# Order of TensorE's work within an attention unit: five runs of one kind in place of seven

## Chip, cores and metric

The kernel runs on one core of one Trainium2 chip. The metric is device time in microseconds (us), as the median of three runs; a profiled execution of the same kernel gives the rows. Engines are called by the profile's short names: PE is TensorE (PEld its weight loads), DVE is VectorE, ACT is ScalarE, POOL is GpSimd, SP is SyncE.

## The reference, cut to what matters

A block of cross attention over 4 batches (256 query tokens, 512 context tokens, width 128, 16 heads of 64), then a feed-forward layer with 8 experts of which two are chosen for each token.

```python
lat, ctx = layer_norm(layernorm(x)), layer_norm(context)
q = heads(lat @ Wq); k, v = heads(split(ctx @ Wkv))
k = apply_rope(k, cos, sin)
attn = clip(einsum('bhnd,bhsd->bhns', q, k) * DHEAD ** -0.5, -11, 11)
out = einsum('bhns,bhsd->bhnd', softmax(attn), v)
x = x + (out.reshape(b, n, INNER) @ Wo + bo)

logits = einsum('th,eh->te', layernorm(x), router_w)   # top 2 of 8, softmax over the two
hmid = gelu(einsum('th,efh->etf', h, w1) + b1)
x = x + einsum('eth,te->th', einsum('etf,ehf->eth', hmid, w2) + b2, combine)
```

## The kernel before, in words

**Units.** The attention is cut into 16 units, n = 0 to 15: batch b = n // 4 and a group of four heads, s = n % 4. Each engine has its own program, written out by hand, and engines meet only at semaphores. Each of PE, ACT and DVE has a function `slot(n)` (L518, L757, L1042) that lists its work in the stretch of unit n; this order is fixed, so an instruction that waits holds back everything behind it on its engine.

**PE in a unit.** Seven runs of one kind follow each other in `slot(n)` of PE: the first half of the scores of unit n (`scores(n, 0)`, L421: 32 small matmuls, four heads at a time on 32 rows each, for two of the four tiles of keys), the keys of unit n + 1 (`keys`, L387: 6 matmuls 128x512), attention weights times values for the first pair of heads of unit n - 1 (`weigh(n - 1, 0)`, L437: 16 matmuls; below this is called PV), `scores(n, 1)`, the queries of unit n + 1 (`queries`, L399: 6 matmuls 128x256), `weigh(n - 1, 1)`, and the values of unit n + 1 (`values`, L409: 12 matmuls 128x256). In units with s = 3 and s = 0 the sums of the softmax follow (`sums`, L450, 16 matmuls for two units). Matmuls of projections use a value split in two parts, `three` (L376, its lines are L378 to L380).

**What else PE does in a unit.** In the first three units of a batch the reciprocals of the sums of the batch before are spread over partitions (`spread(b - 1, k)`, L463; k = 0, 1 in s = 1, k = 2, 3 in s = 2); in s = 3 the batch before is projected (`project`, L476). Units 3 and 4 turn rows of the later context (`turn_more(3)`, `turn_more(4)`, L484), units 13, 14 and 15 hold the three parts of routing the first half of the tokens (`route(0, ...)`, L496). Before the change these stand behind `scores(n, 1)`.

**The rest of a unit.** ACT exponentiates the scores out of PSUM in four pieces (`exps`, L722; L729) and copies queries, attention output and values out of PSUM (`queries_out` L710, `take` L732, `values_out` L715). DVE clips each piece (`clip`, L935; L938) and rotates the keys of unit n + 1 in between (`rotate_cos` L916, `rotate_sin` L922, `rotate_sum` L928); the order is clip, cos, clip, sin, sum, clip, clip. At the end of its slot DVE does what is left over: the split of the next batch's operands (`split`, L895, in s = 2), normalisation of context rows (L886, in units 2 and 3, for `turn_more(3)` and `turn_more(4)`), `w12_lo` (L1022) in units 4, 5, 7 and 8, statistics and normalisation for the router in units 11 and 12. At the start of a slot with s = 1 it does `reciprocals(b - 1)` (L940), which the first `spread` waits for. POOL adds the exponentials of a half of the scores as soon as its two clips are done (`add_tiles`, L1203), and the two halves after that (`add_rounds`, L1208).

**PSUM banks.** Scores take banks 0 to 3, keys banks 6 and 7, queries bank 6, the values of the two halves banks 7 and 6, PV bank 4, sums, spreads and projections bank 5. So values of the second half wait until the queries are out of bank 6 (`q_done`), queries wait until the keys are out of banks 6 and 7 (`k_taken`, after `rotate_sin`), and the next keys wait for both values (`v_done`).

**After the units** comes the feed-forward layer: `up` (L609), weighing on DVE (L1138), `down` (L625). Its first `up` waits for `route(0, "split")` of DVE (L987), which stands in DVE's program behind the last clip and three small copies (L1127 to L1130).

Of the kernel before, what the change touches and what calls it, by code (L numbers as in the profile page):

```python
# [133 lines left out]
def build(nc, x, ctx_in, cos_t, sin_t, vecs, wk, wq, wv, wo, bo, router_t, w1_t, b1_t, w2_t, b2, consts, out):  # L134
    stack = ExitStack()
    with stack:
# [105 lines left out]
        PV_B, SUM_B, KEY_P, QUERY_B, VALUE_B = 4, 5, 3, 6, (7, 6)  # L242
# [130 lines left out]
        def _(pe):  # L373
# [13 lines left out]
            def keys(n):  # L387
                b, g = divmod(n, G)
                if g == 0:
                    pe.wait_ge(split_done, b + 1)  # L390
                after(pe, v_done, 2 * n if n > 1 else 0)
                after(pe, k_taken, n)
                for half in range(2):
                    at = (2 * g + half) * P
                    ins = three(ps[KEY_P][:, half, :], w_split[:, WK_HI + at:WK_HI + at + P],
                                w_split[:, WK_LO + at:WK_LO + at + P], c_parts[:, b % 2, 0, :], c_parts[:, b % 2, 1, :])
                ins.then_inc(k_filled, 1)
# [11 lines left out]
            def values(n, half, to=VALUE_B):  # L409
                b, g = divmod(n, G)  # L410
                w = GH * DH
                if half and n:
                    pe.wait_ge(q_done, n + 1)
# [23 lines left out]
            def weigh(n, pair):  # L437
                pe.wait_ge(v_done, 2 * n + 2)
                pe.wait_ge(clip_done, 4 * n + 2 + pair + 1)
                if pair == 0:  # L440
                    after(pe, pv_taken, n)
                for kt in range(KT):
                    for odd in range(2):
                        h = 2 * pair + odd
                        ins = mm(bank(PV_B)[DH * odd:DH * odd + DH, pair * NQ:(pair + 1) * NQ],  # L445
                                 v_sb[:, n % 2, kt, h * DH:(h + 1) * DH], e_at(n, kt // 2)[:, h, kt % 2, :],
                                 start=(kt == 0), stop=(kt == KT - 1))
                ins.then_inc(pv_done, 1)
# [35 lines left out]
            def turn_more(i):  # L484
# [4 lines left out]
                elif i < 3:  # L489
                    pe.wait_ge(affine, i)  # L490
                else:
                    pe.wait_ge(k_taken, TURN_UNIT[i] + 2)
# [25 lines left out]
            def slot(n):  # L518
# [5 lines left out]
                if more and n:  # L524
                    if n == ROUTE_UNIT[3]:
                        pe.wait_ge(hT_done, 1)
                    keys(n + 1)
                if s == 2 and b:
                    spread(b - 1, 2)
                if s == 3 and b:  # L530
                    project(b - 1)
                if n:
                    weigh(n - 1, 0)
                if s == 1 and b:
                    spread(b - 1, 0)
                scores(n, 1)
                for i in range(3, len(MORE)):
                    if n == TURN_UNIT[i]:
                        turn_more(i)
                if n in ROUTE_UNIT[2:]:  # L540
                    pe.wait_ge(k_taken, n + 2)
                    route(0, ROUTE_UNIT.index(n) - 2)
                if n == UNITS - 1:
                    pe.wait_ge(v_done, 2 * UNITS)
                    route(0, 2)
                if more:
                    queries(n + 1)
                if n:
                    weigh(n - 1, 1)
                if s == 1 and b:  # L550
                    spread(b - 1, 1)
                if s == 2 and b:
                    spread(b - 1, 3)
                if more:
                    if n + 1 == TURN_UNIT[3] + 1 or n + 1 == TURN_UNIT[4] + 1:
                        pe.wait_ge(affine, TURN_UNIT.index(n) + 1)
                    if n == ROUTE_UNIT[2]:
                        pe.wait_ge(hT_done, 1)
                    if n == ROUTE_UNIT[3]:
                        pe.wait_ge(logits_taken, 1)  # L560
                    values(n + 1, 0)
                    values(n + 1, 1)
                if n == 1:
# [94 lines left out]
            weigh(UNITS - 1, 0)  # L658
            weigh(UNITS - 1, 1)
# [28 lines left out]
        def _(act):  # L688
# [21 lines left out]
            def queries_out(n, at=QUERY_B):  # L710
                act.wait_ge(q_filled, n + 1)
                after(act, scores_done, 2 * n - 2)
                copy(flat(q_sb[:, n % 2, :, :]), bank(at)).then_inc(q_done, 1)
# [43 lines left out]
            def slot(n):  # L757
# [3 lines left out]
                exps(n, 0, 1)  # L761
                if n in W_HI_UNIT:
                    w12_hi(W_HI_UNIT.index(n))
                if s == 2 and b + 1 < B:
# [7 lines left out]
                    context_hi(b + 1)  # L772
                exps(n, 1, 0)
                exps(n, 1, 1)
                if n in TURN_UNIT[3:]:
                    affine_more(TURN_UNIT.index(n))
                if n == UNITS - 1:
                    route(0, 2)
                if more:
                    queries_out(n + 1)  # L780
                if n:
                    take(n - 1)
# [33 lines left out]
            queries_out(0, FIRST_QUERY_B)  # L816
# [51 lines left out]
        def _(dve):  # L868
# [65 lines left out]

            def clip(n, r, i):  # L935
# [106 lines left out]
            def slot(n):  # L1042
                b, s = divmod(n, G)
                more = n + 1 < UNITS
                if s == 1 and b:
# [11 lines left out]
                if more and n:  # L1057
                    rotate_sin(n + 1)
                    rotate_sum(n + 1)
                if s == 1 and b:  # L1060
                    scale(b - 1, 0)
                if s == 2 and b:
                    scale(b - 1, 2)
                if s == 3 and b:
                    residual(b - 1)
                clip(n, 1, 0)
# [24 lines left out]
                if n == ROUTE_UNIT[2]:  # L1091
                    route(0, "turned")
                if n == ROUTE_UNIT[3]:
                    route(0, "logits")
# [198 lines left out]
```

## Time and profile before

| | |
|---|---|
| median of 3 runs | 325.59 us (324.58 to 326.58) |
| the profiled execution | 326.25 us, of which the span of the profile is 324.5 us |
| busy in the span | PE 292.8 us (90%), DVE 237.7 (73%), POOL 176.8 (54%), ACT 157.1 (48%) |
| granted clock of PE, mean over the span | 0.98 |
| chain of waits, shares of the span | PE 49%, DVE 22%, issue 12%, ACT 5%, POOL 5% |
| units 0 to 15 on PE | from 17.7 to 244.8 us of the span |

The page of the profile shows the whole execution; the rows further down come from views of stretches of it. In a row of the timeline the first number is the start in the span, the second the duration until the last instruction of the row ends, both in us; a row with xN merges N instructions of one line. Matmuls overlap, so the time that a run takes is read from its start to the start of the next run.

### The profile page before, as it was taken

The page shows a single profiled execution, that of the slowest core. Times are in us where ns is not written, and L with a number is a line of the kernel's source. Part 1 is how long each engine was busy: PE and PEld are TensorE (multiplying, and loading weights), DVE is VectorE, ACT ScalarE, POOL GpSimd, SP SyncE. Part 2 cuts the span into 40 slices and gives each one's busy share as a digit, 9 for nine tenths or more (in the row PEclk, how much of TensorE's full clock was granted, in tenths as well). Part 3 has the DMA queues.
Part 4 walks back from the last instruction along what each step waited for, and adds up shares of the span by engine and source line. Part 5 has one row for each costly group of instructions (what it writes and reads, how often), then busy time and mean ns, then how long its engine had stood idle before and what let it go on. Part 6 is the DMA issues. An engine that isn't in the chain of part 4 may idle for free.

```text
span 324.5 us, 6268 instructions
## 1 busy us (share of the span) xinstructions
PE 292.8 (90%) x2522; PEld 214.6 (66%) x2522; DVE 237.7 (73%) x374; ACT 157.1 (48%) x224; POOL 176.8 (54%) x99
## 2 busy tenths in 40 slices
PE   7768988899999699999987999889893999989995
PEld 7656666576676486767767767667671578756673
DVE  5868969999788964689696459967758194874443
ACT  2646555446456505463461245344532453657763
POOL 2217996563666523662663176364726074768772
PEclk9999999999999979999995999999999899999999
DMA  7950000000002000000000000000000000000101
GB/s 218 343 183 1 2 2 0 3 2 0 2 10 121 2 1 2 1 2 2 0 3 8 2 0 2 2 0 3 2 0 0 2 0 0 3 1 0 34 0 32
DMA packets 7500, 8.05 MB, mean 25 GB/s; under 512 B 912, under 2 KB 6432, under 8 KB 7216
## 3 DMA queue, kind: packets, MB, share of 16 engines
q1 hardware_dynamic: 7472, 7.66, 7.6%
q8 instruction: 20, 0.33, 0.4%
q14 instruction: 8, 0.07, 0.1%
HBM read 7.13 MB, written 0.52 MB: 24 GB/s over the span
## 4 chain that ended last, share of the span: by engine, by line
PE 49%; DVE 22%; issue 12%; ACT 5%; POOL 5%; SPq 4%; DMA 1%; POOLq 0%; DVEq 0%; ACTq 0%
PE ps L432 11%; PE ps L445 9%; PE ps L378 6%; PE ps L379 5%; PE ps L380 5%; PE ps L480 4%; DVE e_buf L938 3%; ACT e_buf L729 3%; DVE c_parts L906 3%; DVE rope_s L925 2%; DVE k_rot L919 2%; SPq L356 2%; PE ps L459 2%; DVE cT_all L886 2%; PE ps L636 2%
## 5 line engine op out<-in xcount | busy, mean ns | idle before, releaser
L1203 POOL TENSOR_TENSOR half_sum<-e_buf 128x1024 f32<-128x1024 f32 x32 | 79.9, 2497 | 103.0 <-DVE e_buf L938 102.9
L729 ACT ACTIVATE e_buf<-ps 128x1024 f32<-128x1024 f32 x64 | 62.1, 1022 | 95.6 <-PE ps L432 95.6
L938 DVE TENSOR_SCALAR e_buf<-e_buf 128x1024 f32<-128x1024 f32 x64 | 47.0, 750 | 33.4 <-ACT e_buf L729 33.2
L432 PE MATMUL ps<-q_sb,k_rot 32*128 32x256 f32 x1024 | 64.3, 387 | 2.6 <-ACT e_buf L729 2.6
L445 PE MATMUL ps<-e_buf,v_sb 128*64 128x256 f32 x512 | 62.2, 386 | 0.0
L432 PEld LDWEIGHTS ps<-q_sb,k_rot 32*128 32x128 f32 x1024 | 49.3, 184 | 14.3 <-issue 7.8
L1251 POOL TENSOR_TENSOR w_split<-e_buf,w_split 128x512 fp32r<-128x512 f32 x31 | 40.0, 1298 | 24.1 <-ACT w_split L837 20.4
L445 PEld LDWEIGHTS ps<-e_buf,v_sb 128*64 128x64 f32 x512 | 34.0, 137 | 20.8 <-issue 4.1
L1138 DVE TENSOR_TENSOR e_buf<-e_buf,ps 128x512 f32<-128x512 f32 x32 | 21.4, 685 | 24.4 <-ACT e_buf L831 15.3
L1208 POOL TENSOR_TENSOR key_sum<-half_sum 128x1024 f32<-128x1024 f32 x16 | 38.4, 2398 | 1.2
L831 ACT ACTIVATE e_buf<-ps,b_sb 128x512 f32<-128x512 f32 x32 | 22.0, 687 | 19.3 <-PE ps L380 19.3
L932 DVE TENSOR_TENSOR k_rot<-k_rot,rope_s 128x512 f32<-128x512 f32 x16 | 24.9, 1559 | 1.7
L719 ACT COPY v_sb<-ps 128x512 f32<-128x512 f32 x32 | 18.8, 587 | 13.2 <-PE ps L380 11.3
L837 ACT CAST w_split<-e_buf 128x512 fp32r<-128x512 f32 x32 | 19.7, 614 | 10.4 <-DVE e_buf L1138 10.4
L919 DVE TENSOR_TENSOR k_rot<-ps,cos_sb 128x1024 f32<-128x1024 f32 x16 | 19.5, 1217 | 6.5 <-PE ps L380 6.5
L378 PE MATMUL ps<-w_split,c_parts 128*128 128x256 f32 x64 | 19.3, 301 | 4.2 <-POOL w_split L1219 1.2
L378 PE MATMUL ps<-c_parts,w_split 128*128 128x512 f32 x32 | 15.3, 477 | 6.7 <-DVE c_parts L906 5.8
L925 DVE TENSOR_TENSOR rope_s<-ps,sin_sb 128x1024 f32<-128x1024 f32 x16 | 19.4, 1215 | 0.0
L378 PE MATMUL ps<-w_split,w_ffn 128*128 128x512 f32 x32 | 13.8, 433 | 6.1 <-DVE w_split L987 5.5
L379 PE MATMUL ps<-w_split,c_parts 128*128 128x256 f32 x64 | 18.0, 282 | 0.0
L380 PE MATMUL ps<-w_split,c_parts 128*128 128x256 f32 x64 | 18.0, 281 | 0.0
L480 PEld LDWEIGHTS ps<-wo_sb,o_scaled 128*128 128x128 f32 x128 | 17.1, 215 | 0.8 <-issue 0.3
(118 smaller groups left out, 494.7 us busy)
## 6 DMA issues: line engine op xcount, KB each, us to landing
w_ffn_raw<-w_t SPq DMA_DIRECT2D x2, 1024.0 KB, 6.1
cT_all<-ctx_in SPq DMA_DIRECT2D x1, 768.0 KB, 8.4
e_buf<-wk SPq DMA_DIRECT2D x1, 512.0 KB, 4.3
e_buf<-wq SPq DMA_DIRECT2D x1, 512.0 KB, 5.2
e_buf<-wv SPq DMA_DIRECT2D x1, 512.0 KB, 6.5
o_sb<-consts SPq DMA_DIRECT2D x1, 512.0 KB
wo_sb<-wo SPq DMA_DIRECT2D x1, 512.0 KB
x_all<-x SPq DMA_DIRECT2D x1, 384.0 KB, 9.3
```

Source lines behind the costliest of these rows:

```text
L378: mm(dst, w, m, start=start, stop=False)
L379: mm(dst, w_lo, m, start=False, stop=False)
L380: return mm(dst, w, m_lo, start=False, stop=stop)
L432: ins = mm(bank(h)[:, (kt % 2) * NQ:(kt % 2 + 1) * NQ], k_rot[rows, n % 2, half, kt * P:(kt + 1) * P], q_sb[rows, n % 2, half, :], start=( ...
L445: ins = mm(bank(PV_B)[DH * odd:DH * odd + DH, pair * NQ:(pair + 1) * NQ], v_sb[:, n % 2, kt, h * DH:(h + 1) * DH], e_at(n, kt // 2)[:, h, ...
L480: ins = mm(bank(SUM_B)[:, t * D:(t + 1) * D], o_scaled[:, pair, t * P:(t + 1) * P], wo_sb[:, pair, :], start=(pair == 0), stop=(pair == PA ...
L729: nc.scalar.activation(e_at(n, r)[:, 2 * i:2 * i + 2, :, :].rearrange("p h k q -> p (h k q)"), flat(ps[i][:, :, :]), ACT.Exp, scale=SCALE) ...
L919: v.tensor_tensor(k_rot[:, n % 2, :, :], ps[KEY_P][:, :, :], cos_sb[:].unsqueeze(1).to_broadcast([P, 2, NK]), ALU.mult).then_inc(k_cos, 1)
L938: v.tensor_scalar(e, e, E_MIN, E_MAX, ALU.max, ALU.min).then_inc(clip_done, 1)
L1203: nc.gpsimd.tensor_tensor(half_sum[:, r, :, :], e[:, :, 0, :], e[:, :, 1, :], ALU.add).then_inc(half_done, 1)
L1208: nc.gpsimd.tensor_tensor(flat(key_sum[:, n % 3, :, :]), flat(half_sum[:, 0, :, :]), flat(half_sum[:, 1, :, :]), ALU.add).then_inc(ksum_do ...
L1251: nc.gpsimd.tensor_tensor(mid_lo[:, n % BUF, :], mid[:, n % BUF, :], mid_hi[:, n % BUF, :].bitcast(F32), ALU.subtract).then_inc(mid_lo_don ...
```

## The change

The order of PE becomes: `scores(n, 0)`, `keys(n + 1)`, PV of both pairs of unit n - 1, `scores(n, 1)`, then queries and values of unit n + 1 in one run. `spread` 0 and 2 stand ahead of PV, `spread` 1 and 3 behind the values. In units 3, 4, 13 and 14 (`between`) the turn or the router's part stands right behind `scores(n, 0)`, then PV, then the keys. The values' second half goes to bank 4, PV's own, so it waits for `take` (`pv_taken`) and no longer for the queries. The queries are copied out by DVE in place of ACT, behind the rotation and ahead of the last two clips; ACT's `take` stands ahead of its last two exponentials. DVE's `scale` of s = 1 and 2 stands ahead of `rotate_sum`. DVE's "turned" and "logits" of the router move from the end of slots 13 and 14 to their start.

```diff
-        PV_B, SUM_B, KEY_P, QUERY_B, VALUE_B = 4, 5, 3, 6, (7, 6)
+        PV_B, SUM_B, KEY_P, QUERY_B, VALUE_B = 4, 5, 3, 6, (7, 4)
...
             def keys(n):
-                after(pe, v_done, 2 * n if n > 1 else 0)
+                after(pe, v_done, 2 * n - 1 if n > 1 else 0)
...
             def values(n, half, to=VALUE_B):
                 if half and n:
-                    pe.wait_ge(q_done, n + 1)
+                    after(pe, pv_taken, n - 1)
...
-            def weigh(n, pair):
-                pe.wait_ge(v_done, 2 * n + 2)
-                pe.wait_ge(clip_done, 4 * n + 2 + pair + 1)
-                if pair == 0:
-                    after(pe, pv_taken, n)
+            def weigh(n):
+                pe.wait_ge(v_done, min(2 * n + 4, 2 * UNITS))
+                after(pe, pv_taken, n)
+                for pair in range(2):
+                    pe.wait_ge(clip_done, 4 * n + 2 + pair + 1)
...
             def turn_more(i):
-                    pe.wait_ge(k_taken, TURN_UNIT[i] + 2)
+                    pe.wait_ge(v_done, 2 * TURN_UNIT[i] + 1)
```

`slot(n)` of PE:

```diff
                 scores(n, 0)
-                if more and n:
-                    if n == ROUTE_UNIT[3]:
-                        pe.wait_ge(hT_done, 1)
-                    keys(n + 1)
-                if s == 2 and b:
-                    spread(b - 1, 2)
-                if s == 3 and b:
-                    project(b - 1)
-                if n:
-                    weigh(n - 1, 0)
-                if s == 1 and b:
-                    spread(b - 1, 0)
-                scores(n, 1)
-                for i in range(3, len(MORE)):
-                    if n == TURN_UNIT[i]:
-                        turn_more(i)
+                between = n in TURN_UNIT[3:] + ROUTE_UNIT[2:4] and more
+                if n in TURN_UNIT[3:]:
+                    turn_more(TURN_UNIT.index(n))
                 if n in ROUTE_UNIT[2:]:
-                    pe.wait_ge(k_taken, n + 2)
+                    pe.wait_ge(v_done, 2 * n + 1)
                     route(0, ROUTE_UNIT.index(n) - 2)
-                if n == UNITS - 1:
-                    pe.wait_ge(v_done, 2 * UNITS)
-                    route(0, 2)
-                if more:
-                    queries(n + 1)
-                if n:
-                    weigh(n - 1, 1)
-                if s == 1 and b:
-                    spread(b - 1, 1)
-                if s == 2 and b:
-                    spread(b - 1, 3)
-                if more:
-                    if n + 1 == TURN_UNIT[3] + 1 or n + 1 == TURN_UNIT[4] + 1:
+                if between:
+                    weigh(n - 1)
+                    if n in TURN_UNIT[3:]:
                         pe.wait_ge(affine, TURN_UNIT.index(n) + 1)
                     if n == ROUTE_UNIT[2]:
                         pe.wait_ge(hT_done, 1)
                     if n == ROUTE_UNIT[3]:
                         pe.wait_ge(logits_taken, 1)
+                if more and n:
+                    keys(n + 1)
+                if s in (1, 2) and b:
+                    spread(b - 1, 2 * (s - 1))
+                if s == 3 and b:
+                    project(b - 1)
+                if n and not between:
+                    weigh(n - 1)
+                scores(n, 1)
+                if n == UNITS - 1:
+                    route(0, 2)
+                if more:
+                    queries(n + 1)
                     values(n + 1, 0)
                     values(n + 1, 1)
+                if s in (1, 2) and b:
+                    spread(b - 1, 2 * (s - 1) + 1)
```

`slot(n)` of ACT:

```diff
                 exps(n, 0, 1)
+                if n in TURN_UNIT[3:]:
+                    affine_more(TURN_UNIT.index(n))
...
+                if n:
+                    take(n - 1)
                 exps(n, 1, 0)
                 exps(n, 1, 1)
-                if n in TURN_UNIT[3:]:
-                    affine_more(TURN_UNIT.index(n))
...
-                if more:
-                    queries_out(n + 1)
-                if n:
-                    take(n - 1)
```

DVE, the new function and `slot(n)`:

```diff
+            def queries_out(n):
+                dve.wait_ge(q_filled, n + 1)
+                dve.wait_ge(q_done, n)
+                after(dve, scores_done, 2 * n - 2)
+                v.tensor_copy(flat(q_sb[:, n % 2, :, :]), bank(QUERY_B)).then_inc(q_done, 1)
...
+                if n == ROUTE_UNIT[2]:
+                    route(0, "turned")
+                if n == ROUTE_UNIT[3]:
+                    route(0, "logits")
...
                     rotate_sin(n + 1)
+                if s in (1, 2) and b:
+                    scale(b - 1, 2 * (s - 1))
+                if more and n:
                     rotate_sum(n + 1)
-                if s == 1 and b:
-                    scale(b - 1, 0)
-                if s == 2 and b:
-                    scale(b - 1, 2)
                 if s == 3 and b:
                     residual(b - 1)
+                if more:
+                    queries_out(n + 1)
                 clip(n, 1, 0)
                 clip(n, 1, 1)
```

At the end of the program `weigh(UNITS - 1, 0)` and `weigh(UNITS - 1, 1)` become one call.

## Rows read from the trace of the kernel before

**Rows 1.** Windows of three units: start:end, length, busy time by engine, PEclk.
```profile
55.27:69.88 14.61, 13.27 (x142) 9.34 (x141) 14.51 (x15) 7.73 (x11) 8.82 (x4) 1.00 0.01 2
69.88:83.03 13.15, 13.15 (x145) 9.34 (x141) 11.27 (x12) 7.71 (x10) 7.67 (x4) 1.00 0.00 1
129.44:142.18 12.74, 12.74 (x141) 8.92 (x137) 8.26 (x9) 7.05 (x9) 7.80 (x4) 1.00 0.01 2
```

**Rows 2.** Waits by engine, line and releaser: total, times, longest.
```profile
PE ps L378 <- DVE c_parts L906: 5.8, 3, 2.8
PE ps L378 <- DVE w_split L987: 5.5, 1, 5.5
PE ps L384 <- DVE rope_s L925: 2.2, 2, 1.2
PE ps L378 <- DVE rope_s L925: 1.9, 3, 0.9
PE ps L378 <- DVE xT_all L983: 1.2, 1, 1.2
PE ps L378 <- DVE logits L991: 0.9, 1, 0.9
```

**Rows 3.** Timeline of PE in unit 8, starts of its runs, and PV after the units.
```profile
132.96 1.95 PE L445 MATMUL ps<-e_buf,v_sb 128*64 128x256 f32 x16
134.84 2.01 PE L432 MATMUL ps<-q_sb,k_rot 32*128 32x256 f32 x32
136.78 0.39 PE L378 MATMUL ps<-x_parts,w_split 128*128 128x256 f32 x1
137.68 1.95 PE L445 MATMUL ps<-e_buf,v_sb 128*64 128x256 f32 x16
139.56 0.38 PE L378 MATMUL ps<-w_split,c_parts 128*128 128x256 f32 x1
139.78 0.28 PE L379 MATMUL ps<-w_split,c_parts 128*128 128x256 f32 x1
139.90 0.28 PE L380 MATMUL ps<-w_split,c_parts 128*128 128x256 f32 x1
...
253.22 3.76 PE L445 MATMUL ps<-e_buf,v_sb 128*64 128x256 f32 x32
```

**Rows 4.** Timeline of POOL, units 8 and 9.
```profile
139.88 3.28 POOL L1203 TENSOR_TENSOR half_sum<-e_buf 128x1024 f32<-128x1024 f32 x1 [2.44 <-DVE e_buf L938]
143.24 2.38 POOL L1208 TENSOR_TENSOR key_sum<-half_sum 128x1024 f32<-128x1024 f32 x1
```

**Rows 5.** Timeline of DVE, units 8 and 9, and one copy of unit 13.
```profile
133.19 1.22 DVE L919 TENSOR_TENSOR k_rot<-ps,cos_sb 128x1024 f32<-128x1024 f32 x1
...
134.92 1.22 DVE L925 TENSOR_TENSOR rope_s<-ps,sin_sb 128x1024 f32<-128x1024 f32 x1
...
139.73 1.21 DVE L1026 TENSOR_TENSOR w_ffn<-w_ffn_raw,w_ffn 128x1024 fp32r<-128x1024 f32 x1
142.32 1.76 DVE L942 RECIPROCAL recip<-ps 128x256 f32<-128x256 f32 x1 [1.38 <-PE ps L459]
144.11 1.67 DVE L944 CAST recip_hi<-recip 128x256 fp32r<-128x256 f32 x1
145.81 0.48 DVE L946 SCALAR_TENSOR_TENSOR recip_parts<-recip_hi,sel_sum_minus,recip 128x256 fp32r<-128x256 f32 x1
...
215.24 0.68 DVE L983 COPY xT_all<-ps 128x512 f32<-128x512 f32 x1
```

**Rows 6.** Timeline of DVE, the normalisations at the end of slots 2 and 3.
```profile
57.30 3.18 DVE L886 TENSOR_SCALAR cT_all<-cT_all,mv,rstd 128x128 f32<-128x128 f32 x4
...
67.55 5.36 DVE L886 TENSOR_SCALAR cT_all<-cT_all,mv,rstd 128x128 f32<-128x128 f32 x4
```

**Rows 7.** Windows behind the two long waits of units 7 and 11, columns as in rows 1.
```profile
113.51:116.60 3.09, 3.09 (x8) 2.52 (x9) 0.67 (x2) 0.13 (x1) 0.00 (x0) 0.50 0.00 0
172.18:178.30 6.12, 6.12 (x22) 5.55 (x23) 3.60 (x5) 0.00 (x0) 1.25 (x1) 0.50 0.05 11
```

More of the change, by code:

```diff
@@ L435, in scores @@
                 ins.then_inc(scores_done, 1)
-            def weigh(n, pair):
-                pe.wait_ge(v_done, 2 * n + 2)
-                pe.wait_ge(clip_done, 4 * n + 2 + pair + 1)
-                if pair == 0:
-                    after(pe, pv_taken, n)
[L442 to L448, printed above, removed]
+            def weigh(n):
[3 more added lines that the diff above has]
+                    pe.wait_ge(clip_done, 4 * n + 2 + pair + 1)
+                    for kt in range(KT):
+                        for odd in range(2):
+                            h = 2 * pair + odd
+                            ins = mm(bank(PV_B)[DH * odd:DH * odd + DH, pair * NQ:(pair + 1) * NQ],
+                                     v_sb[:, n % 2, kt, h * DH:(h + 1) * DH], e_at(n, kt // 2)[:, h, kt % 2, :],
+                                     start=(kt == 0), stop=(kt == KT - 1))
+                    ins.then_inc(pv_done, 1)
             def sums(n):
@@ L657, in _ @@
             up(1)
-            weigh(UNITS - 1, 0)
-            weigh(UNITS - 1, 1)
+            weigh(UNITS - 1)
             pe.wait_ge(b2_done, 1)
@@ L708, in affine_more, with first_queries_out @@
                             2 if rows == "c" else 0).then_inc(affine, 1)
[L710 to L713, printed above, removed]
+            def first_queries_out():
+                act.wait_ge(q_filled, 1)
+                copy(flat(q_sb[:, 0, :, :]), bank(FIRST_QUERY_B)).then_inc(q_done, 1)
             def values_out(n, half, at=VALUE_B):
@@ L815, in _ @@
             weight_hi(2)
-            queries_out(0, FIRST_QUERY_B)
+            first_queries_out()
             values_out(0, 0, FIRST_VALUE_B)
@@ L1090, in slot @@
                     route(0, "norm")
-                if n == ROUTE_UNIT[2]:
-                    route(0, "turned")
                 if n == ROUTE_UNIT[3]:
-                    route(0, "logits")
                     route(0, "choose")
```

## The prediction, made before the changed kernel was run

> **What bounds the kernel now.** I read the windows unit by unit first, then the table of waits, then the timelines of PE, DVE and POOL side by side. In the windows the reader is to see that PE is busy for all of an ordinary unit (12.74 of 12.74 us) and for all of unit 4, while DVE, ACT and POOL are not [rows 1]. So between 17.7 and 244.8 us PE sets the pace, and what PE waits for adds to the time. In the table of waits the reader is to see that these waits are few, and that DVE stands behind them: 5.8 us for the split operands of the next batch (nearly all of it in units 7 and 11), 5.5 us ahead of the first `up`, and some 6 us of short ones [rows 2]. In the timelines the question is how late DVE and POOL are when PE arrives, because the change moves PE's waits as well as its runs.
>
> **The change part by part.**
>
> *Two boundaries fewer.* In a run of three-part matmuls a step takes 0.12 us, but the first step of the values takes 0.22, and the six queries take 0.90 us in place of 0.72 [rows 3]: about 0.2 us of such a run is its two ends. 16 matmuls of PV take 1.88 us from start to start; 32 in one run last only 1.81 more than 16 (3.76 less 1.95), so a run of PV has about 0.07 of ends, and both pairs take 3.69 [rows 3]. Joining queries and values and joining PV saves 0.27 us in a unit. An ordinary unit falls from 12.74 to 12.47. In 14 units: -3.8 us.
>
> Scores, keys and PV keep their neighbours otherwise, so nothing else of PE's own work changes. No DMA is moved, and POOL's program stays as it is. The Trainium skill, "TensorEngine Tiling (Array Packing)", section Key Properties, says that a change of tiling mode drains the engine; "TensorE: Matmul & The Clock Gate", Phases on the wall clock, puts a drain at about 128 cycles, 0.053 us at 2.4 GHz. By these two pages the saving would be an estimated 28 x 0.053 = 1.5 us in place of 3.8, and the forecast 2.3 us higher; I take the rows.
>
> *Waits that the new order hides.* Queries now come a whole PV run later, so in ordinary units they don't wait for the rotation of the keys; the turn and the router's parts leave that place too. The four kinds of short waits add up to 6.2 us [rows 2]; 0.3 of them lie in unit 1, whose end is set by POOL's normalisation of rows, so I count -5.9. The wait of unit 0's values for the queries also goes, but unit 1 then waits longer on POOL: nothing; if POOL were earlier, at most another 1 us of gain.
>
> *Second scores later.* In unit 8 the second scores start 5.40 us into the unit; after the change 3.52 (scores and keys) + 3.69 (PV) = 7.21 [rows 1, 3]. Their exponentials and clips follow. Before, the last clip is over 3.1 us behind the end of the second scores, where POOL starts (139.88, [rows 4]), so 10.4 us into a unit of 12.74. After: 9.15 + about 3.0 = 12.1 of 12.47. DVE's copy of the queries (0.68 by the nearest row, a copy of the same shape out of PSUM [rows 5]) falls into the wait for the exponentials. In an ordinary unit this is hidden: exponentials are done at 11.2, queries copied at 10.9, rotated keys there at about 10.3, and the next scores start at 12.47 (11.48 without sums). But everything that DVE and POOL do *behind* the last clip now starts 0.4 us before the unit's end in place of 2.3. POOL's two adds (3.28 and 2.38, [rows 4]) run until 4.5 into the next unit. While POOL adds, a DVE instruction on SBUF alone doesn't get through: the cast of the reciprocals takes 1.67 us, until 0.16 behind the end of POOL's add [rows 4, 5], and four rows of 128x128 take 5.36 us [rows 6]. So PE finds the following not ready.
>
> *New waits at the head of five units.*
> - Unit 3: `turn_more(3)` now stands behind the first scores, 1.94 us into the unit. The rows that it turns are normalised at the end of DVE's slot 2, until 57.30 + 3.18 = 60.48, which is 5.21 into unit 3 [rows 1, 6]: a wait of 3.3 even if nothing moves. DVE's tail of slot 2 comes 0.65 later (the copy) and PE 1.0 earlier: 4.9.
> - Unit 4: the same for `turn_more(4)`, ready at 72.91, 3.0 into the unit: 1.1 if nothing moves [rows 1, 6]. But in unit 3 the keys now come behind turn and PV, so rotation, copy and clips are late: last clip 0.85 into unit 4, normalised (5.36) at 6.2: 4.2.
> - Units 5 and 9: the first `spread` (3.5 into the unit) needs the reciprocals. Before they are ready 4.1 into unit 9 (146.29), and PE wants them at 5.4; the new place alone costs 0.6. With DVE's weight split (1.21) behind the late clips and both cast and last step stuck behind POOL's two adds they are ready at 7.15 and 6.65: 3.65 and 3.15.
> - Unit 13: the router's turn needs four rows normalised at the end of slot 12: -0.4 + 5.36 = 5.0 into the unit, where PE comes at 1.94: 3.05. At the least 0.
>
> Sum 18.95, at the least 5.6.
>
> *Rotation in units 3, 4, 13, 14.* Keys come directly ahead of the second scores there. From cos to the end of sin DVE takes 2.95 us [rows 5], the second scores 1.94: queries wait 1.1 in units 3 and 4, 0.7 in 13 and 14, where `spread` lies between: +3.6. In 13 and 14 the copied queries are 0.35 and 0.4 late for the next scores: +0.75.
>
> *Split.* In units 6 and 10 DVE's split comes behind the late clips and POOL's adds: its end moves by some 0.8, and PE arrives 0.1 to 0.4 earlier. The waits of units 7 and 11 grow from 2.8 each to 3.7 and 4.1: +2.2 (between 0 and 3).
>
> *Tail.* In unit 15 second scores stand behind all of PV, so the last clips come one PV later, 1.88, and DVE's copies and `route(0, "split")` with them. PE already waits 5.5 us there [rows 2], so all of it shows: +1.9.
>
> *Clock.* Behind the waits of 2.8 us in units 7 and 11 the granted clock was 0.50, the 1.2 GHz level, for 3.1 and 6.1 us of work [rows 7]. Half of that is lost: 1.5 to 3.0 us a time. All five new waits are longer than 2.8. I take 1.5 each, as behind unit 7: +7.5 (0 if none falls, 15 by unit 11).
>
> **The sum.** -3.8 - 5.9 + 18.95 + 3.6 + 0.75 + 2.2 + 1.9 + 7.5 = +25.2 us on the profiled execution's 326.25, so 351.45. The median of the runs shown is 0.66 lower: 350.8.
>
> **The rivals.**
> - *Heads wait, but nothing drifts* (DVE and POOL catch up within a unit, waits are too short for the clock): -3.8 - 5.9 + 5.6 + 3.6 + 1.9 = +1.4, so 327; with half of the drift about 334. For it: in ordinary units PE leaves DVE 4.5 us idle [rows 1]. Against: POOL's adds can't start before the last clip, and they block DVE just there.
> - *Faster.* One mechanism: a boundary costs more than the stream of matmuls shows. It decides where the saving is more than the floors: with 5.6 + 3.6 + 1.9 = 11.1 against 5.9 of waits that go, 14 units must save over 5.2 us, 0.37 each. At 0.8 us each (11.2 us): 326.25 - 11.2 - 5.9 + 11.1 = 320.3, 319.6 on the median. Against: ends of 0.2 and 0.07 in the rows, and the head of unit 3, which needs rows that DVE demonstrably has 3.3 us later.
> - *The clock falls as behind unit 11 each time*: 7.5 us more, 358, and with waits of units 7 and 11 longer too over 362.
> - *The switch isn't what the ends cost* (the saving of 3.8 doesn't come): 354.6, inside the forecast's range.
>
> **How the numbers follow.** Forecast (338 to 362, the last rival's 354.6 and part of the slow clock with it) 0.68; no drift or half of it (327 to 338) 0.18; over 362 0.08; faster or about 320 to 326 0.06. Likeliest 350.8. For 8 in 10 the range reaches into the second case, of which it leaves out 0.05: 329 to 362. About 1% is what a measurement can tell from no change here: faster by more (below 322.3) 0.05; within 1% (to 328.8) 0.07; slower 0.88.
>
> **What would show it.** Right: PE's waits in the table name DVE's normalisation (L886) in units 3, 4 and 13 and the last step of the reciprocals (L946) in units 5 and 9, 3 to 5 us each, with a clock of 0.50 behind them; the ordinary units take 12.5; the wait ahead of the first `up` is about 7.4. Wrong: units 3 and 4 no longer than before, reciprocals ready 3.5 into units 5 and 9, clips over well before the unit's end, or ordinary units well below 12.4.

## The result, and the profile after

The changed kernel takes 357.52 us (median of 4 runs, 356.28 to 358.24); the kernel before, run beside it, takes 326.08 (324.58 to 327.88). The ratio is 1.096 (95% interval 1.089 to 1.102): 31 us slower. The forecast was 350.8 with a range of 329 to 362. The profiled execution's span is 355.5 us against 324.5.

The page of after (span, busy time of PE, its row in 40 slices, its clock in the same slices):

```profile
span 355.5 us, 6253 instructions
...
PE 300.3 (84%) x2522; PEld 221.2 (62%) x2522; DVE 254.3 (72%) x389; ACT 147.4 (41%) x209; POOL 176.8 (50%) x99
...
PE   6769697685869978997999599888997399999995
...
PEclk9989879698998998999699899989999699999999
```

PE does the same work in 7.5 us more of busy time (292.8 before), and its share of the span falls from 90% to 84%. So the loss has two parts: PE stands idle, and some of its work runs slower. The waits of after, PE alone (total, times, longest):

```profile
PE ps L384 <- DVE cT_all L876: 13.2, 4, 4.5
PE ps L378 <- DVE c_parts L896: 8.6, 2, 4.6
PE ps L474 <- DVE recip_parts L942: 6.8, 2, 3.5
PE ps L378 <- DVE w_split L983: 6.7, 1, 6.7
PE ps L378 <- DVE rope_s L915: 4.0, 4, 1.1
```

L876, L942, L896, L983 and L915 are L886, L946, L906, L987 and L925 of before. Against [rows 2], three of the four waits for normalised rows (L876; 11.8 of the 13.2 us, in units 3, 4 and 13; the fourth lies ahead of unit 0) and those for the last step of the reciprocals (L942) are new, the wait for the split (L896) is half as long again, and the waits for "turned" (L983 of before, a copy to `xT_all`) and "logits" are gone. Windows of after: the first three units, then units 3, 4, 5, 8 and 9, then short stretches behind waits (columns as in [rows 1], PEclk is the last but two):

```profile
17.66:58.41 40.75, 34.85 (x334) 26.29 (x333) 32.04 (x72) 18.55 (x25) 26.06 (x14) 0.87 0.07 25
...
58.41:79.53 21.12, 15.48 (x141) 10.50 (x140) 13.34 (x15) 7.36 (x10) 7.51 (x3) 0.84 0.00 1
79.53:99.62 20.09, 14.84 (x145) 10.20 (x141) 12.96 (x14) 7.35 (x9) 7.11 (x3) 0.92 0.00 1
99.62:116.93 17.31, 13.79 (x128) 9.88 (x124) 14.37 (x16) 5.89 (x8) 8.01 (x3) 0.90 0.00 1
...
150.41:162.81 12.40, 12.40 (x140) 8.96 (x136) 9.86 (x10) 6.37 (x8) 7.67 (x3) 1.00 0.01 3
162.81:181.09 18.28, 14.99 (x129) 10.47 (x125) 14.15 (x16) 4.97 (x7) 7.98 (x3) 0.81 0.00 1
...
64.95:69.00 4.05, 4.05 (x18) 2.42 (x20) 0.54 (x1) 0.78 (x1) 0.00 (x0) 0.50 0.02 4
...
169.69:175.00 5.31, 5.31 (x24) 3.15 (x26) 5.31 (x7) 0.00 (x0) 2.35 (x1) 0.50 0.00 0
```

Unit 8, an ordinary one, is 0.34 us shorter than in [rows 1] and PE is busy for all of it: there the change does what its order says. Units 3 and 4 grow by 6.5 and 6.9 us against [rows 1], units 5, 9 and 13 by 4.9, 5.7 and 3.4. The timeline of PE in after at the heads of these units, and ahead of the first `up`:

```profile
64.95 1.11 PE L384 MATMUL ps<-ident,cT_all 128*128 128x128 f32 x4 [4.53 <-DVE cT_all L876]
65.99 5.55 PE L446 MATMUL ps<-e_buf,v_sb 128*64 128x256 f32 x32
...
85.68 0.66 PE L384 MATMUL ps<-ident,cT_all 128*128 128x128 f32 x4 [4.14 <-DVE cT_all L876]
86.27 5.36 PE L446 MATMUL ps<-e_buf,v_sb 128*64 128x256 f32 x32
...
106.72 0.47 PE L474 MATMUL ps<-recip_parts,sel_head 128*128 128x256 f32 x2 [3.52 <-DVE recip_parts L942]
107.13 5.36 PE L446 MATMUL ps<-e_buf,v_sb 128*64 128x256 f32 x32
...
169.69 0.77 PE L474 MATMUL ps<-recip_parts,sel_head 128*128 128x256 f32 x2 [3.29 <-DVE recip_parts L942]
170.39 6.25 PE L446 MATMUL ps<-e_buf,v_sb 128*64 128x256 f32 x32
...
232.66 0.63 PE L384 MATMUL ps<-ident,cT_all 128*128 128x128 f32 x4 [3.10 <-DVE cT_all L876]
...
281.06 0.77 PE L378 MATMUL ps<-w_split,w_ffn 128*128 128x512 f32 x1 [6.67 <-DVE w_split L983]
```

In the brackets is the wait; the next row shows its second price. PV of both pairs, 3.76 us in [rows 3], takes 5.36 to 6.25 behind each wait, because the granted clock is at its lower level of 1.2 GHz for part or all of it. Why the data are late stands on DVE and POOL. DVE in after, end of slots 2 and 3 and start of slot 5:

```profile
61.76 3.13 DVE L876 TENSOR_SCALAR cT_all<-cT_all,mv,rstd 128x128 f32<-128x128 f32 x4
...
79.13 1.28 DVE L934 TENSOR_SCALAR e_buf<-e_buf 128x1024 f32<-128x1024 f32 x2
80.33 5.30 DVE L876 TENSOR_SCALAR cT_all<-cT_all,mv,rstd 128x128 f32<-128x128 f32 x4
...
101.55 1.74 DVE L938 RECIPROCAL recip<-ps 128x256 f32<-128x256 f32 x1
103.33 0.69 DVE L940 CAST recip_hi<-recip 128x256 fp32r<-128x256 f32 x1
104.06 2.52 DVE L942 SCALAR_TENSOR_TENSOR recip_parts<-recip_hi,sel_sum_minus,recip 128x256 fp32r<-128x256 f32 x1
```

POOL in after, its adds at the same places:

```profile
58.83 2.46 POOL L1201 TENSOR_TENSOR half_sum<-e_buf 128x1024 f32<-128x1024 f32 x1 [4.15 <-DVE e_buf L934]
61.37 2.67 POOL L1206 TENSOR_TENSOR key_sum<-half_sum 128x1024 f32<-128x1024 f32 x1
...
80.49 2.38 POOL L1201 TENSOR_TENSOR half_sum<-e_buf 128x1024 f32<-128x1024 f32 x1 [3.03 <-DVE e_buf L934]
82.95 2.34 POOL L1206 TENSOR_TENSOR key_sum<-half_sum 128x1024 f32<-128x1024 f32 x1
...
100.57 3.30 POOL L1201 TENSOR_TENSOR half_sum<-e_buf 128x1024 f32<-128x1024 f32 x1 [3.03 <-DVE e_buf L934]
103.95 2.35 POOL L1206 TENSOR_TENSOR key_sum<-half_sum 128x1024 f32<-128x1024 f32 x1
```

Unit 4 starts at 79.53. Its head is a chain: the last two clips of unit 3 end at 80.41, POOL's two adds start on them and end at 85.29, DVE's normalisation stands beside the adds and ends 0.34 us behind them, and PE's turn follows. Of the four rows of that normalisation two take 2.37 and 2.50 us and end 0.08 behind an add each, the other two take 0.34 each. In unit 5 the cast passes between the two adds (0.69, where [rows 5] have 1.67), and the last step of the reciprocals, 0.48 us in [rows 5], takes 2.52 and ends 0.28 behind the second add.

### The profile page after: what moved, and what is told of

It is laid out like the page before. It is cut to its first block, busy times and chain, and to the rows that moved or that the text cites. A ratio compares the mean times of both kernels' runs of the same rounds, so it can differ in the third digit from the quotient of the medians.

```text
span 355.5 us, 6253 instructions
## 1 busy us (share of the span) xinstructions
PE 300.3 (84%) x2522; PEld 221.2 (62%) x2522; DVE 254.3 (72%) x389; ACT 147.4 (41%) x209; POOL 176.8 (50%) x99
## 4 chain that ended last, share of the span: by engine, by line
PE 47%; DVE 26%; issue 12%; POOL 4%; ACT 4%; SPq 4%; DMA 1%; POOLq 0%; DVEq 0%; ACTq 0%
PE ps L446 14%; PE ps L432 9%; PE ps L378 5%; DVE e_buf L934 4%; DVE cT_all L876 4%; PE ps L380 4%; PE ps L379 4%; PE ps L481 3%; DVE rope_s L915 3%; ACT e_buf L721 2%; DVE c_parts L896 2%; SPq L356 2%; PE ps L630 1%; DVE recip_parts L942 1%; PE ps L384 1%
## 5 line engine op out<-in xcount | busy, mean ns | idle before, releaser
L432 PE MATMUL ps<-q_sb,k_rot 32*128 32x256 f32 x1024 | 67.5, 402 | 3.8 <-ACT e_buf L721 3.3
L446 PE MATMUL ps<-e_buf,v_sb 128*64 128x256 f32 x512 | 68.8, 429 | 0.0
L432 PEld LDWEIGHTS ps<-q_sb,k_rot 32*128 32x128 f32 x1024 | 51.7, 193 | 16.5 <-issue 8.3
L934 DVE TENSOR_SCALAR e_buf<-e_buf 128x1024 f32<-128x1024 f32 x64 | 51.2, 820 | 10.0 <-ACT e_buf L721 10.0
L446 PEld LDWEIGHTS ps<-e_buf,v_sb 128*64 128x64 f32 x512 | 39.9, 155 | 25.3 <-issue 11.5
L730 ACT COPY o_sb<-ps 128x512 f32<-128x512 f32 x16 | 9.4, 586 | 91.3 <-PE ps L446 79.1
L929 DVE COPY q_sb<-ps 128x512 f32<-128x512 f32 x15 | 10.2, 683 | 19.8 <-PE ps L380 19.8
L378 PE MATMUL ps<-c_parts,w_split 128*128 128x512 f32 x32 | 15.5, 485 | 9.6 <-DVE c_parts L896 8.6
L922 DVE TENSOR_TENSOR k_rot<-k_rot,rope_s 128x512 f32<-128x512 f32 x16 | 22.5, 1405 | 1.0
L711 ACT COPY v_sb<-ps 128x512 f32<-128x512 f32 x32 | 17.7, 594 | 4.4 <-PE ps L380 3.9
L915 DVE TENSOR_TENSOR rope_s<-ps,sin_sb 128x1024 f32<-128x1024 f32 x16 | 19.4, 1214 | 0.0
L378 PE MATMUL ps<-w_split,c_parts 128*128 128x256 f32 x64 | 18.2, 284 | 1.2 <-POOL w_split L1217 1.2
L379 PE MATMUL ps<-w_split,c_parts 128*128 128x256 f32 x64 | 18.1, 283 | 0.0
```

What stands on the lines that cost most here:

```text
L378: mm(dst, w, m, start=start, stop=False)
L379: mm(dst, w_lo, m, start=False, stop=False)
L432: ins = mm(bank(h)[:, (kt % 2) * NQ:(kt % 2 + 1) * NQ], k_rot[rows, n % 2, half, kt * P:(kt + 1) * P], q_sb[rows, n % 2, half, :], start=( ...
L915: v.tensor_tensor(rope_s[:], ps[KEY_P][:, :, :], sin_sb[:].unsqueeze(1).to_broadcast([P, 2, NK]), ALU.mult).then_inc(k_taken, 1)
L922: v.tensor_tensor(at[:, 0, :], at[:, 0, :], rope_s[:, 1, :], ALU.subtract).then_inc(k_turned, 1)
L934: v.tensor_scalar(e, e, E_MIN, E_MAX, ALU.max, ALU.min).then_inc(clip_done, 1)
```

## Experiments

The theory: the consumers moved to the heads of five units come there before DVE has their data, since the later second scores push DVE's leftovers behind POOL's adds; and behind each wait the clock falls. The rivals: the five runs in themselves cost it (second scores a whole PV later); the clock has little part in it. Times of whole kernels are medians, of 2 runs where nothing else is said, ratios are against the kernel before on the same chip (326.7 to 327.2 us), and lengths of units and waits are those of one profiled execution.

**1. Turns and router parts late again** (from after):

```diff
-                if n in TURN_UNIT[3:]:
-                    turn_more(TURN_UNIT.index(n))
-                if n in ROUTE_UNIT[2:]:
...
-                    route(0, ROUTE_UNIT.index(n) - 2)
...
                 scores(n, 1)
+                if n in TURN_UNIT[3:]:
+                    turn_more(TURN_UNIT.index(n))
+                if n in ROUTE_UNIT[2:]:
...
+                    route(0, ROUTE_UNIT.index(n) - 2)
```

with ACT's and DVE's parts of them (`affine_more`, "turned", "logits") moved back in step.

> The changed kernel with one part undone: the turns of units 3 and 4 and the router's parts of units 13 and 14 stand behind the second scores again, keys ahead of PV in every unit. My theory (PE stands at the head of units 3, 4 and 13 until DVE's leftovers of the unit before are done): units 3 and 4 fall from 21.1 and 20.1 us to about 14 each; unit 13 gains little, because its first spread now waits for reciprocals that come behind the same normalisation; total 357.5 - 13 = about 344. Rival (the late clips cost by themselves, wherever the turn stands): no more than 3 us less, 355 to 358.

342.2 us, ratio 1.047 (1.041 to 1.052). Units 3 and 4 fall from 21.1 and 20.1 us to 15.5 and 13.2, as the theory says. Unit 13 gets longer (18.9 to 20.7): without the router's wait at its head, `spread` there waits itself, up to 4.1 us. Not all of the 15 us is the edit's: units 0 to 2, which it does not touch, took 37.6 us in this profiled execution and 40.75 in that of after.

**2. Spread late again** (from after): `spread(b - 1, 0)` and `spread(b - 1, 2)` behind PV.

```diff
-                if s in (1, 2) and b:
-                    spread(b - 1, 2 * (s - 1))
...
                 if n and not between:
                     weigh(n - 1)
+                if s in (1, 2) and b:
+                    spread(b - 1, 2 * (s - 1))
```

> The changed kernel with one part undone: spread 0 and 2 behind PV in place of ahead of it. My theory: the waits of 3.5 and 3.3 us at the head of units 5 and 9 go, and the slow clock behind them (1.7 and 2.9 us), so 357.5 - 11 = about 346, unit 5 near 12.3 and unit 9 near 12.3 us. Rival (reciprocals that late hold up DVE's rotation too, and PE waits at the queries instead): 353 to 357.

350.95 us, ratio 1.073 (1.067 to 1.080). Units 5 and 9 fall from 17.3 and 18.3 to 13.7 and 13.5: the waits at their heads go, but PE is then early for the rotated keys (0.94 us) and the exponentials (0.55). Units 3, 4 and 7 are together 3.6 us longer than in after (66.4 against 62.8). The parts of that which the profile shows are clock and the wait behind it: PV of unit 3 6.01 in place of 5.55, the projection of unit 7 5.22 in place of 3.97. So the gain is real and smaller than the theory had it.

**3. Both late**: experiments 1 and 2 in one. What is left is the five runs by themselves, with the queries' copy on DVE, which no run separates from them.

> Both undone: turns, router's parts and spreads at their old places, but still PV of both pairs in one run ahead of the second scores and queries and values in one run (five runs). My theory: all five new waits go; what stays against the kernel before is -3.8 us for the boundaries, about +1.8 at the tail and up to +4 in units 0 to 2 where the clock fell: 327 to 331 us. Rival (five runs cost by themselves, because clips come 1.7 us later in every unit): over 337.

332.43 us (4 runs), ratio 1.020 (1.014 to 1.026), a little above the expected 327 to 331 and below the rival's 337: the five runs without any early consumer already cost 2%, about 6.4 us, though ordinary units take 12.4. PE's waits in its profile:

```profile
PE ps L378 <- DVE c_parts L893: 9.9, 3, 4.6
PE ps L378 <- DVE w_split L980: 7.4, 1, 7.4
PE ps L432 <- ACT e_buf L718: 3.6, 3, 2.5
PE ps L378 <- DVE xT_all L976: 2.3, 1, 2.3
```

The split of the next batch and the tail are later by what the second scores are later: 4.1 us more in the split's waits and 1.9 in the tail's than in [rows 2]. That is more than the 4.7 us that the shorter units give. Units 0 to 2 take 39.2 us at a clock of 0.91 besides, where before had 37.6 at 1.00; units 7 and 11 lost no more to the clock than before (0.85 and 0.92, in before 0.92 and 0.85).

**4. Turns and router parts early, in seven runs** (from before): the new place of these parts alone, with ACT's and DVE's parts of them; the keys of these units come behind the first PV.

```diff
                 scores(n, 0)
+                if n in TURN_UNIT[3:]:
+                    turn_more(TURN_UNIT.index(n))
+                if n in ROUTE_UNIT[2:]:
...
+                    route(0, ROUTE_UNIT.index(n) - 2)
+                if between:
+                    weigh(n - 1, 0)
                 if more and n:
                     keys(n + 1)
```

> The kernel before (seven runs) with one part of the change alone: turns and router's parts of units 3, 4, 13 and 14 right behind the first scores, keys behind the first PV there. My theory: unit 3 waits 3.3 us at its head and the clock falls (1.5 to 2.5), unit 4 waits 1 to 4 us because the rotation of unit 3 is late, unit 13 about 1 us: 333 to 338 us. Rival (the place does nothing unless second scores are later too): 326 us.

336.14 us, ratio 1.028 (1.021 to 1.035). PE waits 3.19 us at the head of unit 3 and 1.52 at that of unit 4, where the prediction had 3.3 and 1.1 "if nothing moves". In after it is 4.53 and 4.14: the difference is the drift that only the five runs bring.

These four make an account, in per cent of the kernel before: five runs alone 2.0; early spreads on top of them 4.7 - 2.0 = 2.7; early turns on top 7.3 - 2.0 = 5.3; the sum 10.0, where both together are 9.6. Early turns cost 2.8 in seven runs and 5.3 in five. Each ratio has an interval of about 0.6 either way, and units 0 to 2 differ by up to 3 us, or 1%, between executions that have the same instructions there (see below), so that the sum comes out this near is in part luck.

**5. Six runs** (from before): queries and values joined behind the second PV, values' second half in bank 4, PV of the two pairs left apart.

```diff
-                if more:
-                    queries(n + 1)
                 if n:
                     weigh(n - 1, 1)
...
                 if more:
+                    queries(n + 1)
                     values(n + 1, 0)
```

> The kernel before with one part of the change: queries and values in one run behind PV of the second pair (six runs, second scores still behind the first PV), values' second half in PV's bank. Turns, spreads and the router's parts stay behind the second scores, the queries' copy stays on ACT. My theory: nothing of DVE's or POOL's work comes later, so only the gain is left: 0.2 us in 14 units, 2.8, and up to 4 of short waits that the later queries hide: 319 to 324 us. Rival (a boundary is worth nothing, its time comes back as a wait): 325 to 327.

327.44 us (12 runs), ratio 0.999 (0.995 to 1.003): no gain. Ordinary units are 0.17 us shorter (12.57 in units 8 and 12), but the second `spread` of a unit is now right behind PV and waits for DVE's `scale`:

```profile
PE ps L473 <- DVE o_scaled L953: 3.9, 5, 1.4
```

In its profiled execution units 0 to 2 are 2.0 us longer than in before as well, at a clock of 0.91.

**6. Extra matmuls in the five waits** (from after): while PE waits at the heads of units 3, 4, 5, 9 and 13 it does matmuls whose results nobody reads, 20 to 30 a time. Nothing else is changed, so the data come no earlier.

```diff
+            def warm(count, to):
+                for _ in range(count):
+                    mm(bank(to)[:, 0:NQ], w_split[:, WV_HI:WV_HI + P], w_split[:, WV_HI:WV_HI + NQ], start=True, stop=True)
...
+                if n in (3, 4, 13):
+                    pe.wait_ge(v_done, 2 * n + 1)
+                    warm({3: 30, 4: 28, 13: 20}[n], 7)
...
+                if n in (5, 9):
+                    pe.wait_ge(v_done, 2 * n + 2)
+                    pe.wait_ge(pv_taken, n - 1)
+                    warm({5: 24, 9: 22}[n], 4)
```

> The changed kernel with extra matmuls on the projection's weights, whose result nobody reads, in the five waits at the heads of units 3, 4, 5, 9 and 13 (30, 28, 24, 22 and 20 of 256 columns). The waits stay as long. My theory (the clock falls behind these waits and makes the following turn and PV some 10 us longer in all): PEclk 1.00 behind them, PV there 3.6 us again, total about 347. Rival (PV is slow there for another reason, or its slowness hides behind DVE): 355 to 358.

346.79 us, ratio 1.063 (1.055 to 1.072). PE at the head of unit 3 in its profile:

```profile
57.86 3.86 PE L423 MATMUL ps<-w_split 128*128 128x256 f32 x30
62.55 0.66 PE L384 MATMUL ps<-ident,cT_all 128*128 128x128 f32 x4 [0.83 <-DVE cT_all L887]
63.14 3.67 PE L450 MATMUL ps<-e_buf,v_sb 128*64 128x256 f32 x32
```

PV is back at 3.67 us. From 1.096 to 1.063 are 3.2% of 327, or 10.6 us. In the profiled executions the five units together take 85.8 us in place of 95.7: 9.9 us, or 2.0 a wait, is what the slow clock behind the five waits cost. The rest of the difference there lies in units 0 to 2 (38.4 against 40.75), which the edit does not touch.

**7. The same, also in unit 0 and ahead of the turns of unit 1**:

```diff
                 scores(n, 0)
+                if n == 0:
+                    warm(18, 4)
...
                 if n == 1:
+                    warm(14, 5)
                     turn_more(0)
```

> As the kernel with extra matmuls in five heads, and 18 more in unit 0 between its scores and 14 ahead of the turns of unit 1. My theory (what the prediction missed in units 0 to 2, some 4 us, is the clock that fell there): another 3 to 4 us less, about 343; units 0 to 2 as long as before the change or shorter. Rival (units 0 to 2 are longer because of their own waits): no more than 1 us less than with five heads alone.

346.0 us, ratio 1.061 (1.053 to 1.069): not to be told from experiment 6. Its profile has the clock at 1.00 from the first scores to unit 3 and these three units in 36.0 us in place of 40.75, but its first scores start at 19.55, 1.9 us later than in after. In this execution the clock is at 0.50 from 15.7 to 19.1, behind a wait of 1.85 us for POOL (1.25 in after), so the last projections ahead of unit 0 run slow. What units 0 to 2 gain on experiment 6 (2.3 us) is so lost again ahead of them, and the total is the rival's, though not by the rival's cause.

**8. Short adds on POOL, in after and in before** (two kernels, the same edit):

```diff
-                nc.gpsimd.tensor_tensor(half_sum[:, r, :, :], e[:, :, 0, :], e[:, :, 1, :], ALU.add).then_inc(half_done, 1)
+                nc.gpsimd.tensor_tensor(half_sum[:, r, :, 0:NQ // 4], e[:, :, 0, 0:NQ // 4], e[:, :, 1, 0:NQ // 4], ALU.add).then_inc(half_done, 1)
```

and `add_rounds` in the same way. Both kernels so leave out three quarters of the sums of the softmax; a constant, set once at the start, stands in their place, and the first scores start 2.7 to 2.8 us later in both. First in after:

> The changed kernel with POOL's adds over a quarter of the columns only: three quarters of the sums of the softmax are left out (the rest is a constant). My theory (DVE's leftovers at a unit's end are stuck behind POOL's two adds): normalisation of four rows falls from 5.4 us to under 2.5, the reciprocals' last step from 2.5 to about 0.5, the waits at the heads of units 3, 4, 5, 9 and 13 by 2 to 3.5 us each, those for the split by about 2.5 each; with some of the clock 332 to 342. Rival (DVE's own length and its late start make the waits, not POOL): 352 to 358.

314.29 us, ratio 0.964 (0.956 to 0.972), 18 us below the lowest that was expected. DVE and POOL of this kernel at the end of slot 2:

```profile
60.07 1.51 DVE L876 TENSOR_SCALAR cT_all<-cT_all,mv,rstd 128x128 f32<-128x128 f32 x4
```

```profile
58.76 0.84 POOL L1201 TENSOR_TENSOR half_sum<-e_buf 128x256 f32<-128x256 f32 x1 [5.71 <-DVE e_buf L934]
59.68 1.05 POOL L1206 TENSOR_TENSOR key_sum<-half_sum 128x256 f32<-128x256 f32 x1
```

The four rows take 1.51 us where they took 3.13, and units 3 and 4 take 15.5 and 14.2. But the kernel before also has waits behind POOL, so it had to be asked what the same edit does there:

> The kernel before (seven runs) with POOL's adds over a quarter of the columns only: three quarters of the sums of the softmax are left out, as in the changed kernel with short adds (314.3 us). My theory (five runs cost only because what DVE has left over at a unit's end meets POOL's two adds, and then PE): without these adds the order matters little. The waits for the split fall from 5.8 to 1.2 us and the slow clock behind them (3.9) goes: 315 to 319 us, no better than five runs with short adds. Rival (five runs cost by themselves): 304 to 309 us.

307.58 us (4 runs), ratio 0.943 (0.936 to 0.950): the rival's number. With short adds the change still costs 0.964 - 0.943 = 2.1% (about 1% either way), some 7 us; with full adds it costs 31. So roughly three quarters of the loss comes by way of POOL's adds. The rest does not: of 6.2 us in the profiled executions, unit 3, whose head still waits 1.3 us, has 2.4, units 4 and 13 have 1.0 and 1.2, the tail 1.7 (its wait is 4.2 against 2.3) and units 0 to 2 1.8, less what ordinary units save.

**9. Extra matmuls in the kernel before**: 20 in the long waits of units 7 and 11, 36 ahead of the first `up`.

```diff
+                    if n in (7, 11):
+                        pe.wait_ge(v_done, 2 * n + 2)
+                        pe.wait_ge(pv_taken, n - 1)
+                        warm(20, 4)
                     keys(n + 1)
...
+            warm(36, 6)
             pe.wait_ge(w12_hi_done, 4)
```

> The kernel before with extra matmuls whose result nobody reads in the waits of units 7 and 11 (20 each) and ahead of the first up (36), nothing else. My theory (the clock behind these three waits costs 1.3, 2.6 and 1.2 us): 320 to 323 us, PEclk 1.00 behind them. Rival (that time is hidden behind DVE): 325 to 327.

322.02 us (6 runs), ratio 0.988 (0.983 to 0.993): faster than both kernels. The row of PE's clock in its page, and PE in unit 7:

```profile
PEclk9999999999999999999999999999999999999999
```

```profile
110.43 2.66 PE L423 MATMUL ps<-w_split 128*128 128x256 f32 x20
113.38 0.50 PE L378 MATMUL ps<-c_parts,w_split 128*128 128x512 f32 x1 [0.29 <-DVE c_parts L915]
114.87 3.73 PE L484 MATMUL ps<-wo_sb,o_scaled 128*128 128x128 f32 x32
```

The keys still come when the split is ready; what follows runs at the full clock. Units 7 and 11 take 19.3 us each.

**10. Six runs with extra matmuls**: experiment 5 with the extra matmuls of experiment 9. Only `spread` 1 was moved behind the values; `spread` 3 stayed ahead of the queries.

```diff
-                if s == 1 and b:
-                    spread(b - 1, 1)
...
                     values(n + 1, 1)
+                if s == 1 and b:
+                    spread(b - 1, 1)
```

> Six runs (queries and values joined behind the second PV, second scores at their old place), with the second spread of a batch behind the values, where the kernel with six runs waited 1.3 us for it, and extra matmuls whose result nobody reads in the waits for the split in units 7 and 11 (20 each) and ahead of the first up (36). My theory (in the kernel with six runs the gain of the boundaries was eaten by that wait and by the clock): 2 us for the boundaries, 3 of the waits, 4 to 5 of the clock: 317 to 321 us. Rival (extra matmuls only replace idle time, six runs gain nothing): 325 to 327.

323.46 us (12 runs), ratio 0.992 (0.989 to 0.995): above what was expected, and no better than experiment 9. Units 7 and 11 take 18.5 in place of 19.3, but units 1, 2, 10 and 13 are each 0.8 to 1.3 us longer than there, units 0 to 2 at a clock of 0.87 in place of 1.00. Joining queries and values brings nothing in this kernel.

## Why the prediction was right, and where its sizes were off

The direction, the five places and the waits behind DVE and POOL came out as predicted; the sum was 6 us short (+25.2 against +31.0 in the profiled executions). It was short at the clock: behind the five waits, and in units 0 to 2, where the profiled execution of after lost 3 us and that of experiment 1, which has the same instructions there, almost nothing. Term by term, in us:

| term | predicted | measured in after |
|---|---|---|
| boundaries, 14 units | -3.8 (0.27 each) | -4.7 (0.34 in unit 8, 0.33 in unit 12) |
| short waits that go | -5.9 | -5.9, their rows are gone |
| head waits, units 3, 4, 5, 9, 13 | 4.9, 4.2, 3.65, 3.15, 3.05 | 4.53, 4.14, 3.52, 3.29, 3.10 |
| rotation, units 3, 4, 13, 14 | +3.6 | +4.0 (four waits) |
| next scores late behind 13 and 14 | +0.75 | +1.0 (0.55 and 0.49) |
| split, units 7 and 11 | +2.2 | +3.0 (4.06 and 4.55, from 2.81 and 2.80) |
| tail | +1.9 | +1.7 (unit 15's start to the first `up`) |
| clock behind the five waits | +7.5 (1.5 each) | +9.9 (experiment 6, the five units) |
| clock in units 0 to 2 | none | 3.4 is left; these units are 3.2 longer |

- **Head waits**: the sum of five is 18.6 where 18.95 was predicted, and most of the steps hold. The last clip ends 0.88 us into unit 4 (predicted 0.85) and the rows are normalised at 6.1 (predicted 6.2). The reciprocals are ready 6.96 and 6.73 into units 5 and 9 (predicted 7.15 and 6.65), but only their last step is stuck; the cast, which the prediction had stuck too, took 0.69 both times. POOL's adds were to run until 4.5 into the next unit; the prediction's own terms (0.4 before the unit's end, 3.28 and 2.38) give 5.3, and in after they end 5.38 into unit 8. Experiment 4 separates the place (3.19 and 1.52) from the drift; experiment 8 shows that the drift's size is POOL's adds. The Trainium skill, "SBUF — State Buffer", Who interferes with whom, says that DVE and GpSimd share a port pair, which DVE needs in its two-port modes and, for reading, when it has two inputs in SBUF, and that against a DVE instruction in a two-port mode the one that issues first holds the pair for its whole instruction while the other blocks. The traces agree with blocking: operations on SBUF alone end 0.28 and 0.34 us behind an add, the reciprocal, which reads PSUM, keeps its 1.74, and with short adds the four rows that took 3.13 take 1.51. Which mode each DVE instruction ran in, no run shows.
- **Boundaries**: 0.34 and 0.33 us in two ordinary units, a little above the rows' 0.27. The estimate by the Trainium skill in the prediction ("TensorEngine Tiling (Array Packing)", Key Properties, with the drain of "TensorE: Matmul & The Clock Gate", Phases on the wall clock), 0.11 a unit, is a third of it; the measurement decides, and the rival by which the saving doesn't come falls.
- **The clock is the mis-sized term.** The prediction took the smaller of two known losses, 1.5 us, for each of the five waits; it was 2.0 each. In the rows, PV lost 1.7 to 2.6 by itself, and the turn of unit 3 took 1.11 in place of 0.66. Behind the split of unit 11 the clock cost less than before: the unit grew by 0.1 us, though its wait grew by 1.75.
- **Units 0 to 2** were costed at a small gain. They took 40.75 us against 37.57, at a clock of 0.87 against 1.00: the wait in unit 0 grew from 2.63 to 2.78, and scores behind it took 3.47 in place of 2.01; ahead of the turns of unit 1 there is a wait of 2.15 for POOL, and the scores behind it took 3.80. That this is the change's doing isn't shown: up to unit 3 experiments 1, 2, 3 and 6 have the program of after and took 37.6, 38.9, 39.2 and 38.4 us, at clocks of 0.95, 0.91, 0.91 and 0.96; experiments 4 and 9 have that of before and took 39.2 and 37.4, at 0.96 and 1.00. These are one execution each; the means, 39.0 of five with that of after and 38.1 of three, are 0.9 apart.
- **The tail**: the wait ahead of the first `up` is 6.67, not about 7.4; a wait of 0.66 for DVE ahead of the sums of unit 15 makes up the rest.
- **The rivals**: "nothing drifts" falls by experiments 3 and 4, "faster" by the ordinary units, which save 0.34 where over 0.37 was needed merely to break even, and by the heads. "The clock as behind unit 11 each time", 358, is the nearest in time, but not by its price: 2.0 a time, not 3.

What stays open: why the clock falls in units 0 to 2 in one execution more than in another with the same instructions, and how much of the 3.2 us the new order brings.

## What to carry to other kernels

Before joining runs of an engine, list what other engines do at the end of a unit and who needs it at the head of the next: a later second half moves all of that, and here 0.33 us saved in an ordinary unit, some 4.7 in all, was paid for with 18.6 us of waits at five heads. A consumer that is moved ahead costs the wait and the slow clock behind it, here 3.7 and 2.0 us a time. An engine that the windows show idle for 4.5 us a unit can still be late: see whether POOL works on SBUF at the place to which a DVE operation moves.

## What was not expected of the hardware

- Behind PE's waits that are filled with matmuls that nobody reads, the granted clock was 1.00; this is worth 1.2% in the kernel before (experiment 9) and some 3% in the changed one (experiment 6).
- POOL's adds cost time though neither POOL nor DVE is full (busy for half and three quarters of the span): cut to a quarter of their columns, they give the kernel before 5.7% and the changed one 13.2% of the time of before.
- The same instructions, units 0 to 2 of after and of experiments 3, 2, 6 and 1, took 40.75, 39.2, 38.9, 38.4 and 37.6 us in their profiled executions, at clocks of 0.87, 0.91, 0.91, 0.96 and 0.95.
